# Third stage of a two-layer FFT-filter convolution: mix banks alternate by tile, mixed halves laid out by inverse unit, four output places

### Which function is being tuned?

```python
# x: (4, 192, 256, 256) float32; P = 8; two layers, each with its own w_proj (192, 192) and fft_filter
def conv(x, w_proj, fft_filter):
    y = jnp.einsum('oc,bchw->bohw', w_proj, x)
    yp = y.reshape(b, c, H // P, P, W // P, P).transpose(0, 1, 2, 4, 3, 5)
    f = jnp.fft.rfft2(yp.astype(jnp.float32))
    f = f * fft_filter
    yp = jnp.fft.irfft2(f, s=(P, P))
    return yp.transpose(0, 1, 2, 4, 3, 5).reshape(b, c, H, W)

def group_norm(v, G=32, eps=1e-5):
    g = v.reshape(B_, G, C_ // G, H_, W_)
    m = jnp.mean(g, axis=(2, 3, 4), keepdims=True)
    s = jnp.var(g, axis=(2, 3, 4), keepdims=True)
    return ((g - m) / jnp.sqrt(s + eps)).reshape(v.shape)

x = x + conv(group_norm(x), L0_w_proj, L0_fft_filter)
x = x + conv(group_norm(x), L1_w_proj, L1_fft_filter)
```

### Which lines change?

Four things are changed, all in the third stage. The PSUM banks of the mixes alternate: they are the four that the inverse's last unit does not use, and the inverse's sets alternate by `(t + u) % 2`. The first mix after an inverse waits for the evictions of five of the six units. The mixed half is laid out by units of the inverse (six times 32 slots x 32 channels) in place of slot by slot, so that one transpose makes one unit's operand, and each unit waits for its own transpose in place of waiting for two at every second unit; the columns of the matrices and of the bias are put in that order where they are made. Output goes to four places: the two of before, and two inside the half that this inverse is reading, in units that have been used up.

```diff
+O_PLAIN, O_WEIGHTS, O_MIXED = range(3)
+O_HOMES = (O_PLAIN, O_WEIGHTS, O_MIXED)
+O_HOME = [O_PLAIN, O_WEIGHTS, O_MIXED, O_PLAIN, O_MIXED, O_WEIGHTS]
...
-        mixed = big[:, 0:HALVES * BLOCK * CH].rearrange("p (h s c) -> p h s c", h=HALVES, c=CH)
-        oring = [v.rearrange("p (q n) -> p q n", n=P)
-                 for v in (big[:, HALVES * BLOCK * CH:HALVES * BLOCK * CH + WIDE * P], wts[:].rearrange("p i r c -> p (i r c)"))]
+        mixed = big[:, 0:HALVES * BLOCK * CH].rearrange("p (h u s c) -> p h u s c", h=HALVES, u=WIDES, c=2 * WIDE)
+        out_plain = big[:, HALVES * BLOCK * CH:HALVES * BLOCK * CH + WIDE * P]
+        out_weights = wts[:].rearrange("p i r c -> p (i r c)")
...
-        psM = [ps[:, 4 + i, 0:UNIT * CH] for i in range(4)]
         psO = [[ps[:, 4 * i + r, :] for r in range(ROWS)] for i in range(2)]
+
+        def mix_bank(t, c, n):
+
+            inverted = max(t - 1 + c, 0)
+            return ps[:, 4 * (1 - inverted % 2) + n % 4, 0:UNIT * CH]
+
+        def inverse_set(t, u):
+            return (t + u) % 2
...
+        def out_home(t, u):
+
+            if O_HOME[u] == O_MIXED:
+                v = half_of(t, 1)[:, u - 2:u].rearrange("p u s c -> p (u s c)")
+            else:
+                v = out_plain if O_HOME[u] == O_PLAIN else out_weights
+            return v.rearrange("p (q n) -> p q n", n=P)
+
+        def stored_there(t, u):
+
+            return 32 * (O_HOME.count(O_HOME[u]) * t + O_HOME[:u].count(O_HOME[u]))
+
+        def by_unit(v):
+
+            return v.rearrange("p (a u i) -> p u a i", a=2, i=WIDE)
...
                 def leave(t, c):
                     half = half_of(t, c)
+                    if t >= 2 and c == 0:
+
+                        act.wait_ge(o_out[O_MIXED], 32 * O_HOME.count(O_MIXED) * (t - 1))
                     for i in range(HALF_UNITS):
                         n = UNITS * t + HALF_UNITS * c + i
                         act.wait_ge(mix_ready, n + 1)
-                        act.copy(half[:, UNIT * i:UNIT * (i + 1), :].rearrange("p s c -> p (s c)"), psM[n % 4]).then_inc(mix_left, 1)
+                        act.copy(half[:, :, UNIT * i:UNIT * (i + 1), :],
+                                 mix_bank(t, c, n).rearrange("p (s u c) -> p u s c", s=UNIT, u=WIDES)).then_inc(mix_left, 1)
 
                 def finish(t, u):
                     m = t * WIDES + u
-                    if m >= ORING:
-                        act.wait_ge(o_out[m % ORING], 32 * (m // ORING))
+                    if stored_there(t, u) and O_HOME[u] != O_MIXED:
+                        act.wait_ge(o_out[O_HOME[u]], stored_there(t, u))
                     for h in range(2):
                         act.wait_ge(inv_ready, 4 * m + 2 * h + 2)
-                        first = 4 * (m % 2) + 2 * h
+                        first = 4 * inverse_set(t, u) + 2 * h
...
-                    la, lb, lpack = layer_operands(g)
+                    la, lb, lpack = (by_unit(l) for l in layer_operands(g))
...
                         if t and c and i == 0:
 
-                            pe.wait_ge(o_done, 2 * WIDES * t)
+                            pe.wait_ge(o_done, 2 * (WIDES * t - 1))
...
-                        if u % 2 == 0:
-                            pe.wait_ge(turned, BLOCKS * (2 * t + 1) + u + 2)
+                        pe.wait_ge(turned, WIDES * (2 * t + 1) + u + 1)
...
-                                        pe.wait_ge(o_done, 2 * (m - 2) + r // 2 + 1)
+                                        pe.wait_ge(o_done, 2 * (m - (1 if u == 0 else 2)) + r // 2 + 1)
                                     rows = slice(BLOCK * r, BLOCK * r + BLOCK)
-                                    cols = slice(CH // 2 * a + WIDE * u, CH // 2 * a + WIDE * (u + 1))
-                                    mm = pe.matmul(psO[m % 2][r][HALF * a:HALF * a + HALF, :], inv_sb[rows, c, :],
-                                                   two[c][rows, :, cols], start=(c == 0), stop=(c == 1),
+                                    mm = pe.matmul(psO[inverse_set(t, u)][r][HALF * a:HALF * a + HALF, :], inv_sb[rows, c, :],
+                                                   two[c][rows, u, :, WIDE * a:WIDE * a + WIDE], start=(c == 0), stop=(c == 1),
...
-                    for j in range(BLOCKS // 2):
-                        for b in (j, j + BLOCKS // 2):
-                            v = half[:, :, BLOCK * b:BLOCK * b + BLOCK].rearrange("p s c -> p c s")
-                            dve.transpose(v, v).then_inc(turned, 1)
+                    for u in range(WIDES):
+                        v = half[:, u].rearrange("p s c -> p c s")
+                        dve.transpose(v, v).then_inc(turned, 1)
```

More of the change, by code:

```diff
@@ L70 @@
 GRAM_END = GROUPS_K * 3 * CH
-ORING = 2
 def slots_of(k):
@@ L170, in build @@
             sem(n) for n in ("mix_ready", "mix_left", "turned", "inv_ready", "o_done"))
-        o_out = [sem(f"o_out{i}") for i in range(ORING)]
+        o_out = [sem(f"o_out{i}") for i in range(len(O_HOMES))]
         class Count:
@@ L771, in _ @@
                             sp.dma_start(out[t, 2 * u + j],
-                                         oring[m % ORING][:, CPAIRS * j:CPAIRS * (j + 1), :]).then_inc(o_out[m % ORING], 16)
+                                         out_home(t, u)[:, CPAIRS * j:CPAIRS * (j + 1), :]).then_inc(o_out[O_HOME[u]], 16)
                     next_loads(t + 2, range(1, LOADS))
-                for s in range(ORING):
-                    sp.wait_ge(o_out[s], 32 * len(range(s, OWN * WIDES, ORING)))
+                for home in O_HOMES:
+                    sp.wait_ge(o_out[home], 32 * O_HOME.count(home) * OWN)
             @block.gpsimd
@@ L818, in leave @@
                         act.wait_ge(mix_ready, n + 1)
-                        act.copy(half[:, UNIT * i:UNIT * (i + 1), :].rearrange("p s c -> p (s c)"), psM[n % 4]).then_inc(mix_left, 1)
+                        act.copy(half[:, :, UNIT * i:UNIT * (i + 1), :],
+                                 mix_bank(t, c, n).rearrange("p (s u c) -> p u s c", s=UNIT, u=WIDES)).then_inc(mix_left, 1)
                 def finish(t, u):
                     m = t * WIDES + u
-                    if m >= ORING:
-                        act.wait_ge(o_out[m % ORING], 32 * (m // ORING))
+                    if stored_there(t, u) and O_HOME[u] != O_MIXED:
+                        act.wait_ge(o_out[O_HOME[u]], stored_there(t, u))
                     for h in range(2):
                         act.wait_ge(inv_ready, 4 * m + 2 * h + 2)
-                        first = 4 * (m % 2) + 2 * h
+                        first = 4 * inverse_set(t, u) + 2 * h
                         src = ps[:, first:first + 2, :].rearrange("p r (n q) -> p q r n", q=WIDE)
-                        dst = oring[m % ORING][:, :, HALF * h:HALF * h + HALF].rearrange("p q (r n) -> p q r n", r=2)
+                        dst = out_home(t, u)[:, :, HALF * h:HALF * h + HALF].rearrange("p q (r n) -> p q r n", r=2)
                         act.activation(dst, src, ACT.Copy, scale=FIN[:, t:t + 1]).then_inc(o_done, 1)
@@ L939, in mix @@
                             k = FREQ_OF[s]
-                            dst = psM[n % 4][:, CH * j:CH * j + CH]
+                            dst = mix_bank(t, c, n)[:, CH * j:CH * j + CH]
                             if s == 0:
@@ L1131, in finish_rows @@
                     for t in range(OWN):
-                        ins = dve.tensor_scalar(bias_row[BLOCK * t:BLOCK * t + 1, :], ps_bias, factors[0:1, t:t + 1], None, ALU.mult)
+                        ins = dve.tensor_scalar(bias_row[BLOCK * t:BLOCK * t + 1, :].rearrange("p (u a i) -> p u a i", a=2, i=WIDE),
+                                                by_unit(ps_bias), factors[0:1, t:t + 1], None, ALU.mult)
                     ins.then_inc(rows_made, 1)
```

### What did one profiled run look like?

How to read it: one execution, slowest core, us unless ns; L and a number is a source line. 1 busy time by engine, 2 the same in 40 slices (tenths; PEclk the granted TensorE clock), 3 DMA queues, 4 the chain that set the end, 5 groups by cost and what they waited for, 6 DMA issues and landing times. The chain is left out here.

```text
span 694.2 us, 15483 instructions; the slowest of 8 cores (678.4 to 694.2 us)
## 1 busy us (share of the span) xinstructions
PE 604.3 (87%) x6385; PEld 538.4 (78%) x6385; DVE 451.0 (65%) x980; ACT 378.3 (54%) x685; POOL 114.0 (16%) x100
## 2 busy tenths in 40 slices
PE   3298979997999979999988997998995996997873
PEld 3298979997999979999986875777972982992831
DVE  0376768985787857878896977971894175076070
ACT  5693573955839367593504701675565446446434
POOL 0330601406033140513371000000000000000000
PEclk9599989999999989999997998999999887787767
DMA  8699992899818996379667998996668997966327
GB/s 256 231 266 280 251 300 65 268 271 253 297 41 297 276 259 224 116 216 276 175 151 153 223 225 239 252 198 164 216 190 306 222 177 309 188 148 243 122 81 284
DMA packets 192878, 151.18 MB, mean 218 GB/s; under 512 B 167572, under 2 KB 172456, under 8 KB 191528
## 3 DMA queue, kind: packets, MB, share of 16 engines
q1 hardware_dynamic: 191672, 148.50, 80.7%
q10 hardware_dynamic: 1136, 1.68, 0.8%
HBM read 68.33 MB, written 56.68 MB: 180 GB/s over the span
## 5 line engine op out<-in xcount | busy, mean ns | idle before, releaser
L459 PE MATMUL ps<-region,big 128*128 128x128 f32 x1392 | 167.0, 284 | 16.5 <-DVE high_low L602 12.5
L459 PEld LDWEIGHTS ps<-region,big 128*128 128x128 f32 x1392 | 164.7, 200 | 17.7 <-issue 17.4
L1155 DVE STREAM_TRANSPOSE big<-big 128x1024 f32<-128x1024 f32 x48 | 102.4, 2239 | 100.7 <-ACT big L819 100.7
L945 PE MATMUL ps<-region,high_low 128*128 128x192 f16 x1280 | 124.4, 268 | 16.1 <-ACT wts L830 16.1
L945 PEld LDWEIGHTS ps<-region,high_low 128*128 128x128 f16 x1280 | 121.7, 107 | 21.0 <-issue 20.0
L361 ACT ACTIVATE region<-big 128x1024 f16<-128x1024 f32 x96 | 100.6, 1049 | 23.4 <-DMA big<-x_gram 23.1
L512 PE MATMUL ps<-region,high_low 128*128 128x64 f16 x512 | 98.6, 193 | 0.1
L819 ACT COPY big<-ps 128x384 f32<-128x384 f32 x128 | 61.4, 480 | 67.6 <-PE ps L945 67.6
L648 DVE SCALAR_TENSOR_TENSOR region<-ps,tscale,region 128x512 f32<-128x512 f32 x119 | 86.9, 747 | 16.7 <-PE ps L519 15.8
L964 PE MATMUL ps<-big,inv_sb 32*64 32x512 f32 x768 | 60.7, 699 | 8.5 <-DVE big L1155 4.8
L384 ACT ACTIVATE big<-ps 128x504 f16<-128x504 f32 x88 | 50.1, 589 | 25.6 <-PE ps L459 24.5
(11 more groups left out here) (204 smaller groups left out, 877.3 us busy)
## 6 DMA issues: line engine op xcount, KB each, us to landing
big<-x_gram SPq DMA_DIRECT2D x96, 512.0 KB, 6.9
kept<-high_low SPq DMA_DIRECT2D x8, 3072.0 KB, 20.1
out<-big SPq DMA_DIRECT2D x24, 512.0 KB, 3.8
out<-wts SPq DMA_DIRECT2D x24, 512.0 KB, 4.1
pre_turned<-high_low SPq DMA_DIRECT2D x4, 1536.0 KB, 21.2
high_low<-pre_turned SPq DMA_DIRECT2D x4, 1536.0 KB, 7.3
big<-by_frequency SPq DMA_DIRECT2D x1, 3264.0 KB, 15.6
big<-by_frequency SPq DMA_DIRECT2D x3, 768.0 KB, 20.6
```

The lines of the kernel that those rows point to most:

```text
L459: mm = pe.matmul(psD[b % 4][:, P * q:P * (q + 1)], xring[:, i % XRING, 4 * (b % 2) + q, :], fwd_sb[:] if b < unscaled(t) else fwd_scale[:, ...
L945: mm = pe.matmul(dst, hl[:, s, x, :], W[:, k, w, :], start=(w == 0 and s > 0), stop=(w == WTILES - 1))
L1155: dve.transpose(v, v).then_inc(turned, 1)
```

### What were the times without the change?

| | before |
|---|---|
| time, median of 3 runs | 691.98 us (691.56 to 694.46) |
| profiled execution: its time; span of the slowest core, 5 | 695.98 us; 694.2 us |
| TensorE matmul busy over the span | 604.3 us (87%) |
| VectorE, ScalarE busy | 451.0 us (65%), 378.3 us (54%) |
| spans of the eight cores | 678.4 to 694.2 us |
| their mean granted clock | 0.906 to 0.940 |
| mix matmuls (L945), 1280 | 124.4 us busy |
| inverse matmuls (L964), 768 | 60.7 us busy |
| transposes (L1155), 48 | 102.4 us busy, 2239 ns each |
| copies of mixed units (L819), 128 | 61.4 us busy, 480 ns each |
| output transfers, 48 of 512 KB | median 3.8 and 4.1 us from issue to landing |

### Did it help?

Change in run time: -3.9%.

The changed kernel takes 666.09 us (median of 4 runs, 665.56 to 667.42), against 693.01 us for the kernel before beside it; the ratio is 0.9614, with a 95% interval of 0.9585 to 0.9643. The profiled execution took 667.42 us, with a span of 665.5 us on core 0. Medians in what follows leave out runs in which one die ran slower than the other; the median of before beside the experiments is 692.15 us over 14 runs.

What follows compares the result with a forecast made beforehand. Inverses were taken as paced by output stores and evictions, not TensorE. Three times 7.7 us (23) plus 5 for the last inverse made 28; less 3 kept back, 25 off 692 gave 667 us, range 656 to 681.

Steps and rivals of the forecast that it cites:

- Three inverses, 6.4 us each, 19 us in all: Each inverse between two mixes, 20.9 us to the next mix and paced by output, falls to about 14.5, taking away 6.4.
- Stores and evictions "should seldom collide": With four output places, only units 3 and 5 wait for same-tile stores, issued three and four units earlier; collisions seldom.
- 3 us kept back for transfers and clock: Held back from the 28 us sum for more closely packed loads and stores and a lower granted clock under denser matmuls.
- 1.3 us for each slow restart behind a pause: At the mix after each of three inverses: 1.3 us of the slow half tile (17.41 us against 15.86) is saved.
- The last inverse, 5 us: At the end: one transpose instead of two brings 2.2 us, removed place waits some 3 us, stores becoming the limit.
- its first two units to stay slow: In the last inverse, the first two units' matmuls were expected still to run slowly, at 6.68 us.
- The layout costs little: In the layout by units, copies, transposes and matmuls move the same elements, so little time is added.
- The strongest way to a slower kernel: Copies writing twelve short runs exceed 0.99 us (now 0.48) and pace 128 units; at 1.25 us, 700 us; slower 0.02.

### Why was the prediction right, and which of its steps were not?

**The main cause.** In the kernel before, an inverse (the six output units behind a mix) was paced by the stores of its two output places. With four places instead of two, and nothing else changed, the kernel went from 685.1 to 666.1 us (alternating banks) and from 691.1 to 673.3 us (fixed banks). That is about 18 of the 27 us. Letting the next mix start while the last unit is still evicted gave 6 to 7 us, measured the same two ways, and the new layout with one transpose per unit about 1 us by itself. These are times of the slowest core; by the mean span of all eight, 684.8 us before and 660.3 after, the three parts are 15, 6 and 3.5 us, in the same order.

**The forecast of 667 us came out at 666.1, and so close only because errors cancelled.** Its terms, against medians over the eight cores:

- *Three inverses, 6.4 us each, 19 us in all.* The mechanism held and the size did not. Inverse 0 went from 21.1 to 12.8 us (8.3 gained), inverse 2 from 21.2 to 14.3 (6.9), but inverse 1 from 22.1 to 24.5 (2.4 lost): 12.8 us. I had put an inverse at 14.5 us with handoffs, from 4.56 us for two units. That row was from a core at a granted clock of 0.81; at full clock a whole inverse of 192 matmuls takes 12.5 us. The 12.8 us are the first unit's matmuls, 2.0 us, then the five evictions that the mix waits for, 2.1 us each, and a handoff: with the stores out of the way ScalarE sets the pace, hardly slower than TensorE.
- *Stores and evictions "should seldom collide", with 3 us kept back for transfers and clock.* This is the step that failed. In inverse 1 the fourth eviction waited 10.2 us for a place (cores 0 and 5; 9.9 to 13.0 on all eight, and this inverse took 24 to 27 us): SyncE issues loads and stores through one queue, and four transposing loads of 1.5 MB each stand ahead of the stores of tile 1. The timeline of SyncE on core 5 before (start us, us, line, operation),

```profile
536.47 34.12 SPq L312 DMA_TRANSPOSE high_low<-kept  x4
573.03 0.81 SPq L771 DMA_DIRECT2D out<-big  x2
```

and on the same core after:

```profile
531.03 35.41 SPq L315 DMA_TRANSPOSE high_low<-kept  x4
566.49 1.81 SPq L797 DMA_DIRECT2D out<-big  x2
568.35 2.30 SPq L797 DMA_DIRECT2D out<-wts  x2
570.69 7.80 SPq L797 DMA_DIRECT2D out<-big  x6
```

  On this core the loads ended at 570.6 us before, 2.4 us ahead of the first unit to be stored. After, the first unit was evicted at 558.1 us, and its store could be issued only at 566.5. The core held a granted clock of 0.81 before, which stretched its mixes, so the sizes are read from all eight. From the start of the loads to the end of the first unit's eviction the median is 33.2 us before and 27.5 after, as the mixes have become faster and the stores ahead of the loads now end some 4 us into the mixes. The four loads themselves took longer, a median of 33.8 us before (31.5 to 35.2) and 36.8 after (35.4 to 41.6); why they did was not tested. So there was little slack to begin with: on cores 1 and 7 the loads already ended 3.2 and 1.1 us behind the first unit in the kernel before, and inverse 1 took 24.1 and 23.5 us there in place of 21. That stood in the trace of before. Moving one load behind the stores brought inverse 1 down to 15.0 us, but the next mixes went from 27.6 to 36.5 us and the kernel took 668.2 us. Loading as many bytes without transposing (which leaves tiles 2 and 3 with tile 1's data) gave 13.3 and 27.1 us, and 654.0 us in all. So the changed kernel loses 12 us to the transposing of these loads, and not to their bytes; how much of it is the queue that they hold and how much the transfer itself the runs do not separate. The Trainium skill, "DMA: Bandwidth & Descriptors", section "Issuing engines are not separate DMA queues", calls the time a sequencer needs to start a DMA "usually small relative to the DMA itself". The trace agrees for the plain stores of before, 0.81 us for a pair against 3.8 us from issue to landing, and not for these loads, 35.41 us for four.
- *1.3 us for each slow restart behind a pause, 3.9 us.* The mechanism held, the size was too small. I compared the half tile behind the pause with the next one, 17.41 with 15.86 us, a difference of 1.55; on that core, held at 0.81, the next one was slow too, which hid most of the price. On core 0 the half tile behind the pause took 16.2 us before, and 13.3 us at full clock. Busy time by window of the kernel before on core 0, across the pause (columns: us, busy PE, PEld, DVE, ACT, POOL with instructions, granted clock, DMA share, GB/s):

```profile
585.00:590.00 5.00, 3.07 (x20) 2.87 (x21) 0.00 (x0) 2.26 (x3) 0.00 (x0) 0.60 0.98 320
590.00:595.00 5.00, 5.00 (x46) 4.77 (x45) 0.00 (x0) 1.99 (x5) 0.00 (x0) 0.72 1.08 203
595.00:600.00 5.00, 5.00 (x63) 5.00 (x61) 0.00 (x0) 2.92 (x7) 0.00 (x0) 1.00 0.97 217
```

  and of the kernel after on core 0, where inverse 0 hands over to the mix:

```profile
525.00:530.00 5.00, 4.93 (x76) 1.50 (x64) 5.00 (x3) 5.00 (x5) 0.00 (x0) 1.00 1.01 364
530.00:535.00 5.00, 4.85 (x59) 4.88 (x60) 0.04 (x1) 4.21 (x8) 0.00 (x0) 1.00 1.04 323
```

  Granted 0.60 and 0.72 of the full clock (2.4 GHz; the lower level is 1.2) after some 5 us with hardly a matmul, and 1.00 without the pause. The three stretches of mixes before the last transpose gave back 1.8, 1.9 and 2.8 us, 6.5 in all, against 3.9 (for the third, 2.2 of its 5.0 us go to the transpose, next term). The first would have given more: in the changed kernel these mixes wait for a load (1.67 us on core 0), which they did not before, and without transposing loads they take 27.1 us in place of 28.0.
- *The last inverse, 5 us.* Right in sum. One transpose in place of two brings its start 2.2 us forward (an idle of 4.83 us became 2.65), and the rest to the end fell from 27.6 to 24.4 us. That the stores of this inverse become its limit held as well: behind the last eviction the span of core 0 ran on for 5.8 us before and for 10.1 after. One part was wrong: I expected its first two units to stay slow, 6.68 us. On core 0 the clock stayed at 1.00 through the shorter gap and all six took 12.7 us; other cores still show 14 us.
- *The layout costs little.* Right. The copies with twelve short runs take 479 ns against 480, the transposes 2091 against 2239 ns. The strongest way to a slower kernel, copies of over 0.99 us, is closed by the first of these numbers. Its threshold of 0.99 us was read on the slow core; at full clock a half tile of 13.3 us hands over a unit every 0.83 us, and the copies stay under that as well.

The sum measured by medians is 12.8 + 6.5 + 2.2 + 3.2 = 24.7 us, against 28 us less 3 kept back. Inverse 1 came out 8.8 us worse than forecast. That was made up by the two other inverses (2.4 us), the restarts (2.6), the last inverse (0.4) and the 3 us kept back. Had only the wait in inverse 1 been foreseen, the forecast would have been further off: that it was this close is luck.

### What carries over to other kernels?

When a wait is removed from one resource, follow every other queue that stands in the same stretch to its end and subtract: a queue that needs 34 us comes to light when the 33 us over it shrink to 27.5, and reordering it only chooses who waits. Read durations on a core and stretch at full clock; a row taken at 0.81 oversizes the work that stays and undersizes what a pause costs. A buffer that the running phase has already used up is a place for its output, if the layout frees it in whole units.

### What did the runs show of the hardware?

- A transposing load holds SyncE's queue about as long as it takes to land: in the changed kernel four take 35.4 to 41.6 us to issue, and the median from issue to landing is 10.6 us. A plain store of 512 KB is issued in 0.4 us where little is under way, and in up to 1.3 us when stores are issued in a row behind the loads (7.80 us for six). Four loads bring 6.3 MB (64 slots x 2 x 192 x 128 values of 2 bytes), so 36.9 us, on core 0, is 171 GB/s, and the 31.5 us of core 0 before are 200 GB/s; both are estimates, as they take the time in the queue for that of the transfer.
- The Trainium skill, "DMA: Bandwidth & Descriptors", section "Latency and other measured facts", has 261 GB/s for a transposing DMA with a non-contiguous middle dimension. It was lower here, at the 171 GB/s above with stores beside the loads. Whether the stores are the reason no run shows.
- Behind pauses of TensorE of 2.3 us (behind inverse 0, in the changed kernel with the mixes back on fixed banks and all six evictions waited for) the next mixes ran at full clock on four cores (27.1 us) and slower on the other four (28.8 us); behind those of some 5 us the clock was 0.60 in one 5 us window and 0.72 in the next.
- Cores 4 and 5 of the profiled execution of before held 0.81 for whole mixes, and cores 6 and 7 of the same die 1.00 (from 600 to 620 us). The Trainium skill, "TensorE: Matmul & The Clock Gate", section "Seeing it yourself", tells of a current limiter that takes a whole die to 13/16 of the clock, 81.2%. The trace agrees with the level and not with the whole die. Why these two cores, the runs don't show.
